# Four graph layers on one core: VectorE reads some edge-pass operands from PSUM

**Profiler page.** How to read it: one execution, slowest core, us unless ns; L and a number is a source line. 1 busy time by engine, 2 the same in 40 slices (tenths; PEclk the granted TensorE clock), 3 DMA queues, 4 the chain that set the end, 5 groups by cost and what they waited for, 6 DMA issues and landing times. The chain is left out here.

```text
span 8810.6 us, 246310 instructions
## 1 busy us (share of the span) xinstructions
PE 6725.1 (76%) x82992; PEld 5928.5 (67%) x82992; DVE 6435.7 (73%) x18105; ACT 3147.8 (36%) x6071; POOL 4534.2 (51%) x3956
## 2 busy tenths in 40 slices
PE   3776666666657999999968999799955666676666
PEld 3444566666647999999967888688844555555555
DVE  6998444444446999999978888788865777777776
ACT  1000111111125666666645665466631111111111
POOL 3888777777710000000005665366626777777774
PEclk7666888888868999999978999899975655656666
DMA  7212333333314333323323343333343222222222
GB/s 98 43 42 48 104 104 102 103 101 101 104 29 114 97 97 96 98 96 98 96 63 105 103 102 90 91 102 102 102 46 47 51 51 51 49 52 49 50 51 43
DMA packets 742088, 697.61 MB, mean 79 GB/s; under 512 B 421094, under 2 KB 547046, under 8 KB 741496
## 3 DMA queue, kind: packets, MB, share of 16 engines
q1 hardware_dynamic: 614008, 539.53, 23.0%
q0 software_dynamic: 126704, 150.92, 9.2%
q10 hardware_dynamic: 912, 0.20, 0.0%
HBM read 639.58 MB, written 50.66 MB: 78 GB/s over the span
## 5 line engine op out<-in xcount | busy, mean ns | idle before, releaser
L827 POOL DMA_INDIRECT soft_G<-soft,soft_idx x1568 | 1592.8, 1016 | 538.7 <-issue 475.1
L827 POOL DMA_INDIRECT msg_G<-msg_src,msg_idx x1176 | 1216.1, 1034 | 364.3 <-issue 350.2
L1787 POOL DMA_INDIRECT sage_chunk_rows<-sage_rows,chunk_src x672 | 1053.8, 1568 | 675.8 <-PE ps L1822 400.9
L1831 ACT ACTIVATE sage_G<-ps 128x384 bf16<-128x384 f32 (+1 forms) x2100 | 1018.0, 485 | 675.3 <-PE ps L1842 673.5
L692 POOL MEMSET acc<- 96x1280 f32 x30 | 34.4, 1163 | 2346.7 <-POOLq L2218 2116.0
L1842 PE MATMUL ps<-T,sage_ohT 128*128 128x192 bf16 x8232 | 1041.0, 248 | 30.5 <-DVE sage_ohT L1754 28.7
L1760 DVE TENSOR_SCALAR sage_ohd<-iota,sage_cols 128x256 bf16<-128x256 bf16 x4116 | 917.6, 285 | 195.1 <-PE ps L1854 194.0
L1854 PE MATMUL ps<-sage_G,sage_ohd 128*128 128x192 bf16 x8232 | 1019.6, 245 | 0.0
L1634 PE MATMUL ps<-att_far,att_ohT 128*128 128x65 bf16 x15582 | 926.4, 194 | 105.4 <-DVE att_ohT L1573 53.5
L1634 PE MATMUL ps<-acc,att_ohT 128*128 128x65 bf16 x15582 | 922.8, 194 | 3.8 <-issue 3.8
L1955 PE MATMUL ps<-ident,soft_G 128*128 128x128 f32 x1568 | 375.7, 419 | 705.3 <-DMA soft_G<-soft,soft_idx 705.3
(11 more groups left out here) (482 smaller groups left out, 13944.2 us busy)
## 6 DMA issues: line engine op xcount, KB each, us to landing
sage_rows<-srow SPq DMA_DIRECT2D x336, 320.0 KB, 3.4
acc<-pair_rows SPq DMA_DIRECT2D x196, 448.0 KB, 3.8
att_rows<-pair_rows SPq DMA_DIRECT2D x147, 448.0 KB, 3.8
msg_edge<-edge_attr SPq DMA_DIRECT2D x196, 256.0 KB
msg_row<-dst_rows SPq DMA_DIRECT2D x196, 256.0 KB
soft_row<-dst_rows SPq DMA_DIRECT2D x196, 256.0 KB
soft_G<-soft,soft_idx POOLq DMA_INDIRECT x1568
sage_rows<-srow SPq DMA_DIRECT2D x84, 288.0 KB
```

The costliest lines, as they stand in the source:

```text
L827: eng.indirect_dma_start(B["G"][h][:, j, :], None, src_table, bass.IndirectOffsetOnAxis(ap=B["idx"][h][:, j:j + 1], axis=0)).then_inc(gath ...
L1787: pool.indirect_dma_start(chunk_rows[n % 2][:, j, :], None, sage_rows, bass.IndirectOffsetOnAxis(ap=chunk_src[:, n, j:j + 1], axis=0)).the ...
L1831: act.activation(G[s % RING][:, 0:m, :], ps[:, s % RING, 0:m * 3 * D].rearrange("p (c n) -> p c n", c=m), ACT.Copy).then_inc(S["taken"], 1)
```

**Old kernel.**

| what | value |
|---|---|
| median of 3 runs | 8817.6 us (8802.47 to 8817.67) |
| profiled execution, span | 8810.6 us |
| VectorE busy | 6435.7 us (73%) |
| GpSimd busy | 4534.2 us (51%) |
| TensorE matmul busy | 6725.1 us (76%) |
| ScalarE busy | 3147.8 us (36%) |

**Task.**

```python
# first layer, per edge, then summed by target
message_in = jnp.concatenate((source_x, target_x, edge_x), axis=1)
message_x = _mlp(message_in, msg_W1, msg_b1, msg_W2, msg_b2)
agg = jax.ops.segment_sum(message_x, targets, num_segments=num_nodes)
...
# last layer
e = jax.nn.leaky_relu(feature[src] @ a_src + feature[dst] @ a_dst, negative_slope=NEG_SLOPE)
emax = jax.ops.segment_max(e, dst, num_segments=N)
ex = jnp.exp(e - emax[dst])
denom = jax.ops.segment_sum(ex, dst, num_segments=N)
num = jax.ops.segment_sum(ex[:, None] * feature[src], dst, num_segments=N)
hm = jnp.where(denom[:, None] > 0, num / denom[:, None], 0.0)
```

**Change tried.** The column ramp is copied to PSUM once per pass, and the one-hot compare reads it there. The node numbers of the chunks are also written to PSUM, and the first pass compares its target rows with them in a two-operand compare in place of the compare with a scalar; the last pass keeps the scalar form. In the last pass the spread sums and the exponentials, with which the messages are multiplied, are written to PSUM and read from it.

```diff
+        node_ps = ps[:, 0, P:P + C]
+        def weights_ps(b):
+            return ps[:, 1, 256 + 32 * b:256 + 32 * (b + 1)].rearrange("p (k j) -> p k j", j=TPC)
...
         def move_bases(dve, to_start):
...
             dve.tensor_scalar(node_of[:], base_bc[:], iota_p1[:, 0:1], -1.0, ALU.add, ALU.add).then_inc(s_next, 1)
+            dve.tensor_scalar(node_ps, base_bc[:], iota_p1[:, 0:1], -1.0, ALU.add, ALU.add).then_inc(s_next, 1)
...
+                        dve.tensor_copy(ps[:, 0, 0:P], iota_f[:]).then_inc(s_const, 1)
+                        n_const[0] += 1
+                        dve.wait_ge(s_const, n_const[0])
                         move_bases(dve, True)
...
-        iota_all = iota_f[:].rearrange("p (o n) -> p o n", o=1).broadcast_to([P, TPC, P])
+        iota_all = ps[:, 0, 0:P].rearrange("p (o n) -> p o n", o=1).broadcast_to([P, TPC, P])
...
-        def row_one_hot(K, dve, c, h, turn, user):
+        def row_one_hot(K, dve, c, h, turn, user, beside_gathers):
...
-            dve.tensor_scalar(B["OHT"][b][:].rearrange("p j n -> p (j n)"), B["row"][b][:], node_of[:, bass.ds(c, 1)], None, ALU.is_equal).then_inc(S["oht"], 1)
+            if beside_gathers:
+                dve.tensor_tensor(B["OHT"][b][:].rearrange("p j n -> p (j n)"), B["row"][b][:], node_ps[:, bass.ds(c, 1)].broadcast_to([P, CE]), ALU.is_equal).then_inc(S["oht"], 1)
+            else:
+                dve.tensor_scalar(B["OHT"][b][:].rearrange("p j n -> p (j n)"), B["row"][b][:], node_of[:, bass.ds(c, 1)], None, ALU.is_equal).then_inc(S["oht"], 1)
...
-            row_one_hot(K, dve, c, h, turn, "pre")
+            row_one_hot(K, dve, c, h, turn, "pre", True)
...
-            row_one_hot(K, dve, c, h, turn, "spread")
+            row_one_hot(K, dve, c, h, turn, "spread", False)
...
-            act.activation(B["e"][b][:, 4], B["e"][b][:, 3], ACT.Exp).then_inc(S["ex"], 1)
+            act.activation(weights_ps(b)[:, 2], B["e"][b][:, 3], ACT.Exp).then_inc(S["ex"], 1)
...
-            sp2 = B["spread"][b]
+            sp2 = weights_ps(b)
...
-            dve.tensor_reduce(sp2[:], ps[:, 4, 0:6 * TPC].rearrange("p (j k m) -> p m j k", k=3, m=2), AX, ALU.add).then_inc(S["joined"], 1)
+            dve.tensor_reduce(sp2[:, 0:2], ps[:, 4, 0:6 * TPC].rearrange("p (j k m) -> p m j k", k=3, m=2), AX, ALU.add).then_inc(S["joined"], 1)
...
-            dve.tensor_tensor(B["msg"][b][:], B["G"][h][:, :, 0:D + 1], wide(B["e"][b][:, 4], D + 1), ALU.mult).then_inc(S["msg"], 1)
+            dve.tensor_tensor(B["msg"][b][:], B["G"][h][:, :, 0:D + 1], wide(weights_ps(b)[:, 2], D + 1), ALU.mult).then_inc(S["msg"], 1)
```

More of the change, by code:

```diff
@@ L2259, in gnn_kernel @@
                   soft, D + 2,
-                  [("msg", [P, TPC, D + 1], F32, 2), ("q", [P, 4], F32, 2), ("parts", [P, 6], BF16, 2), ("spread", [P, 2, TPC], F32, 2), ("e", [P, 5, TPC], F32, 2), ("apart", [1, P], F32, 2),
+                  [("msg", [P, TPC, D + 1], F32, 2), ("q", [P, 4], F32, 2), ("parts", [P, 6], BF16, 2), ("e", [P, 4, TPC], F32, 2), ("apart", [1, P], F32, 2),
                    ("ab", [1, 2 * P], F32, 2), ("part", [D + 1, P], F32, 2), ("pen", [P, TPC, P], F32, 2), ("junk", [P, CE], F32, 1)],
```

**Estimate beforehand.** GpSimd's row gathers were taken to bound both edge passes. From 8817.6 us, 184 of 230 us of gather waiting come off and 2 to 3 us of set-up copies are added: 8635 us, range 8580 to 8715.

**Outcome.** Run time went down by 2.3%.

The changed kernel took 8610.42 us (median of 4 runs, 8607.05 to 8616.84) against 8812.95 us before (8802.47 to 8817.67): a ratio of 0.9766, 95% interval 0.9752 to 0.9779, or 203 us. Its profiled execution has a span of 8614.9 us.

What follows compares the result with a forecast made beforehand.

Steps and rivals of the forecast that it cites:

- The passes are paced by the gathers: Both edge passes: GpSimd's row gathers set the pace, busy 1592.8 us in the last, idle before them nearly all fixed issue.
- Two SBUF operands hold a gather up, a PSUM operand doesn't: Both edge passes: a gather takes 1.96 us after a two-SBUF-operand VectorE compare, 0.94 us under a maximum reading PSUM.
- A fifth of the 230 us of waiting stays, 184 us come off: Gathers of both passes: last pass's target compare and small SBUF operations keep a fifth; 0.8 x 230 = 184 us saved.
- The longer target compare costs 145 us of VectorE time off the path: First pass: target compare grows from 0.49 to 1.23 us, 145 us in all, hidden in VectorE's 800.3 us idle.
- The moved instructions are the ones that matter: Both passes: the change gives the longest two-SBUF-operand instructions a PSUM operand: column compare, message product, first pass's target compare.
- The way to a slower kernel, that PSUM does not free the gathers: First pass: gathers still held, 0.74 us more per chunk by the longer target compare, 8963 us; slower given 0.03.

**Why the prediction was right, and where its sizes were off.**

**The main cause.** The kernel went from 8813 to 8610 us because its two edge passes run at the pace of GpSimd's gathers, and a gather no longer waits for the VectorE instructions that ended most of its waiting before: the column compare in both passes and the last pass's message product, which read all their inputs from SBUF and now read one from PSUM. A gather takes 0.94 us alone; a held one takes longer and ends about 0.81 us after the instruction that it waited for, which is how the held ones are counted below. The gathers of the two passes took 210.9 us less in the profile (2808.9 to 2598.0 us), and the passes, from first gather to last, became 105.4 and 105.3 us shorter. The proof is a run that changed the place of one operand alone: with the first pass's target compare reading its node numbers from SBUF, at the same length within 7 ns and in the same order, its gathers went from 944 to 1013 ns and the kernel from 8610 to 8687 us.

The Trainium skill states a rule of this kind on its page "SBUF — State Buffer", section "Who interferes with whom": a VectorE instruction with two SBUF inputs contends with a GpSimd instruction that reads SBUF, and one with at most one SBUF input outside the two-port modes does not. By that rule, the trace agrees in both directions: the 1.22 us target compare with two SBUF inputs held 132 gathers, the 1.21 us one with a PSUM input none. The same section of the Trainium skill infers that issuing a DMA from GpSimd needs another interface than the one that a `tensor_tensor` takes, so that a `tensor_tensor` would not stall it; for these indirect gathers the 132 held ones decide against that.

Point by point:

- *The passes are paced by the gathers*: right. Idle time before the gathers stayed at 538.7 to 542.2 us and 364.3 to 365.1 us, 88% and 97% of it issue, and in the first pass the gathers' busy and idle time after the change (1110.5 + 365.1 us) is the pass's length to within 8 us (1467.8 us).
- *Two SBUF operands hold a gather up, a PSUM operand doesn't*: right, by the run with one operand moved. The premise was read from two neighbouring pairs in the timeline, a gather of 1.96 us beside the column compare and one of 0.94 us beside an equally long maximum that reads PSUM. Two pairs are little, but the whole trace before bears them out: of the gathers that began well inside those instructions, all 257 under a column compare were held and none of 187 under the maximum.
- *A fifth of the 230 us of waiting stays, 184 us come off*: this is the term that was mis-sized. 211 us of gather time went, and 19 us stayed (9 ns x 1568 + 4 ns x 1176), a twelfth. About 11 of the 19 are no waiting at all, since a gather that nothing holds takes 944 ns in the median and not 940. The fifth that was kept, 46 us for the target compare of the last pass and the small SBUF operations, stood on no row: that compare alone ended 23.9 us of waiting before, about a tenth, and the small operations by themselves under 2 us. Nor did the tenth stay. With the column compare and the message product out of the way the same target compare, 0.49 us long before and 0.50 after, held 96 gathers for 6.7 us in place of 164 for 23.9. The median moved by 203 us and not by 184. The time still lay inside the range, which was wide enough for the mis-sized term.
- *The longer target compare costs 145 us of VectorE time off the path*: right. It grew by 141.8 us (95.4 to 237.2), and VectorE still idles 540.3 us ahead of the message sum. With the 0.49 us scalar form put back alone the kernel took 8616.7 us with an interval that overlaps the changed kernel's.
- *The moved instructions are the ones that matter*: right for the column compare and the message product, empty for the first pass's target compare. Before the change it ended hardly any gather's wait (one, 0.04 us); it directly follows the column compare, behind which the gather had waited already. With only the column ramp in PSUM it held 62 gathers for 9.2 us. Of the 203 us, the ramp alone brings 163 (8648.1 us), and all the rest without the ramp 88 (8722.6 us). The two add up to more than 203; why is not shown, and no run moved the message product alone.
- *The way to a slower kernel, that PSUM does not free the gathers*, did not come about: of the 196 gathers that began well inside the column compare reading PSUM, none waited for its end.

**What to carry to other kernels.**

Where indirect gathers on GpSimd pace a stage, compare the mean of one with the duration of one that nothing holds: the difference times the count is what waiting costs, and the gather's end minus a fixed remainder names the VectorE instruction it waited for. Move one input of the instruction that ends most of the waiting to PSUM first, here a constant ramp that costs one copy per pass, even if the instruction itself gets no faster, or, on an engine that waits anyway, gets longer. Don't add up the parts' shares of the waiting: what a held gather costs depends on how the remaining work falls against the gathers, so a part can be worth more or less alone than its share.

**What the runs showed of the hardware that was not expected.**

What VectorE runs at one early moment, about 0.13 us after a gather's start (0.94 less 0.81 us), decides whether the gather is held; an instruction that VectorE starts later holds only a gather that is held already. In the run with the ramp back in SBUF, 163 gathers of the first pass had begun 0.15 to 0.74 us ahead of a column compare and were running when it started: none took over 0.975 us. The 188 that began 0.1 us or more after its start and over 0.15 us before its end were all held, and ended 0.82 us after it on average. Two gathers that were not held, from the last pass of that run (other instructions left out):

```profile
7400.16 0.95 POOL L837 DMA_INDIRECT soft_G<-soft,soft_idx  x1 [0.31 <-issue]
7400.27 1.22 DVE L922 TENSOR_TENSOR soft_OH<-iota_f,soft_drel 128x1024 f32<-128x1024 f32 x1
7401.41 0.94 POOL L837 DMA_INDIRECT soft_G<-soft,soft_idx  x1 [0.30 <-issue]
```

Here the first gather began 0.11 us ahead of the compare, and the next 0.08 us ahead of its end; neither was held. That is why the same 1.2 us instruction cost 105.4 us in one kernel and 70.2 us in another, and why the longest instruction was not the dearest: in the last pass before the change the 0.68 us message product cost 63.4 us and the 1.23 us column compare 25.3 us, since 109 of the 120 gathers that the compare held began in its last 0.33 us.

The message product shows that a held gather can wait for more than one instruction. Of the 109 gathers that it held before the change, 83 had begun ahead of it, by up to 0.23 us. It follows at once on two small instructions that also read SBUF alone (other instructions left out):

```profile
8016.87 0.21 DVE L2010 TENSOR_SCALAR soft_ab<-soft_apart 1x128 f32<-1x128 f32 x1
8016.92 1.73 POOL L827 DMA_INDIRECT soft_G<-soft,soft_idx  x1 [0.30 <-issue]
8017.01 0.21 DVE L2011 TENSOR_SCALAR soft_ab<-soft_apart 1x128 f32<-1x128 f32 x1
8017.15 0.68 DVE L2034 TENSOR_TENSOR soft_msg<-soft_G,soft_e 128x520 f32<-128x520 f32 x1
```

The gather began under the first small one and ended at 8018.65, 0.82 us after the product. The likely reading is that the small instructions caught it and the product, following without a gap, kept it; no run tests this alone.

The scalar target compare, which reads one SBUF tensor and a scalar per partition, holds gathers too (164 before), though it has one tensor input; it processes 1024 elements in 0.49 us, where the two-tensor form takes 1.21 us. Whether it holds them because of its scalar in SBUF or for another reason, no run tells.
